# The added-up output of the first stretch is copied out of its bank by VectorE, one block later

## What was changed

The copy of the bank goes from ScalarE to VectorE. For blocks 0 to 6 it stands between `sums` and `turned_back` of the next block; for block 7 it stands at the end of that block, in `close`, ahead of `frac` of the second stretch. TensorE waits for the new semaphore `v_at` where it waited for `a_at`.

```diff
@@ tensor: wo and add
                     if j == 0:
-                        t_.wait_ge(a_at, 8)
+                        t_.wait_ge(v_at, 8)
...
                 if s > 3:
-                    t_.wait_ge(a_at, s - 3)
+                    t_.wait_ge(v_at, s - 3)
@@ vector
+            def at_out(s):
+                v.wait_ge(t_ad, 2 * s + 2)
+                v.tensor_copy(AT[:, s * 512:s * 512 + 512], PJ4[s % 4]).then_inc(v_at, 1)
+
             def close(k, s):
                 if k == 0:
+                    if s == 7:
+                        at_out(7)
                     return
...
+                    if k == 0 and s > 0:
+                        at_out(s - 1)
                     turned_back(k, s)
@@ scalar
-            def at_out(s):
-                s_.wait_ge(t_ad, 2 * s + 2)
-                s_.activation(AT[:, s * 512:s * 512 + 512], PJ4[s % 4], AF.Copy).then_inc(a_at, 1)
-
...
-                        if s > 0:
-                            at_out(s - 1)
                         for b in ((1,), (2, 3), (4, 5), (6, 7), (), (), (), ())[s]:
                             rotor(b, s + 2)
...
                     if k == 0 and s == 7:
-                        at_out(7)
                         for i in range(8):
                             sign(i)
```

More of the change, by code:

```diff
@@ L292, in build_program @@
         t_kr, t_v, t_tr, t_ad = sem("t_kr"), sem("t_v"), sem("t_tr"), sem("t_ad")
-        a_at = sem("a_at")
+        v_at = sem("v_at")
         t_wo, t_ff, t_vv, t_q, t_k = sem("t_wo"), sem("t_ff"), sem("t_vv"), sem("t_q"), sem("t_k")
```

## The computation

```python
# layer a (T = 2048, 16 heads of 64), x already normed
k_real = x @ Wk;  v = x @ Wv
k = exp(1j * k_real * 10)
rotors = exp(1j * t * freqs)
out_pos   = real(cumsum(v * rotors) * conj(rotors)) / sqrt(t + 1)
k_shifted = roll(k, 1) with row 0 set to 0
out_assoc = real(cumsum(v * conj(k_shifted)) * k) / sqrt(t + 1)
x = x + (out_pos * gate[:, 0] + out_assoc * gate[:, 1]) @ Wo
# then: x + norm(x) @ sign(w).T,  x + attention(norm(x)),  x + norm(x) @ sign(w).T
```

## Baseline

| what | value |
|---|---|
| time, median of 3 executions | 974.73 us (973.57 to 977.42) |
| profiled execution: its own time, its span | 971.91 us, 970.4 us |
| PE / VectorE (DVE) / ScalarE (ACT) busy over the span | 807.6 / 617.8 / 602.8 us |
| 40 to 60 us of the span: PE / DVE / ACT busy | 12.30 / 15.51 / 18.99 us |
| 60 to 80 us | 14.24 / 17.39 / 18.64 us |
| 80 to 100 us | 7.94 / 17.72 / 16.17 us |
| 100 to 120 us | 12.88 / 18.13 / 12.90 us |
| copies of line 1354 (8 of them), first to last start | 574 to 597 ns each, 51.6 to 115.3 us |

### Profiler output for the unedited kernel

One profiled execution on the slowest core, in us unless ns is written; L12 is line 12 of the kernel. 1 busy time (PEld: TensorE's weight loads), 2 busy tenths in 40 slices (PEclk: granted clock), 3 DMA queues, 4 the chain that ended last, 5 costly groups with the idle time before them and its releaser, 6 DMA issues.

```text
span 970.4 us, 14647 instructions; the slowest of 8 cores (963.0 to 970.4 us)
## 1 busy us (share of the span) xinstructions
PE 807.6 (83%) x4128; PEld 343.4 (35%) x4128; DVE 617.8 (64%) x986; ACT 602.8 (62%) x841; POOL 200.3 (21%) x345
## 2 busy tenths in 40 slices
PE   1765597868998889987798899988898889988976
PEld 1221233324443344433333344433333333333333
DVE  6789969867798877989419954465325522552254
ACT  3599554554475654743245576678887888888810
POOL 2002102122011220111015411161213213430010
PEclk9887797888999979999899999999999999999999
DMA  8959545388572849727889304320221012000102
GB/s 212 220 93 205 86 174 87 120 260 153 149 212 94 267 131 153 199 89 211 258 232 318 108 7 158 105 104 6 77 91 35 12 48 91 37 2 33 48 8 87
DMA packets 43006, 120.81 MB, mean 124 GB/s; under 512 B 3504, under 2 KB 22960, under 8 KB 39728
## 3 DMA queue, kind: packets, MB, share of 16 engines
q1 hardware_dynamic: 32528, 105.19, 33.3%
q0 software_dynamic: 10400, 14.68, 11.2%
HBM read 97.32 MB, written 39.32 MB: 141 GB/s over the span
## 4 chain that ended last, share of the span: by engine, by line
PE 52%; DVE 16%; ACT 13%; issue 11%; DMA 4%; POOL 2%; DVEq 1%; ACTq 0%; SPq 0%; POOLq 0%
PE PTR L651 12%; PE PJB L875 9%; PE PKV L644 6%; PE PJA L644 5%; ACT XNS L1465 4%; PE PJA L651 4%; PE PJB L644 4%; PE PJB L651 3%; DVE R L990 3%; PE PTR L644 3%; PE PKV L852 3%; PE PJA L852 3%; DMA X<-x 2%; DMA q_s<-R 2%; DVE X L1167 1%
## 5 line engine op out<-in xcount | busy, mean ns | idle before, releaser
L1465 ACT ACTIVATE XNS<-PKV 128x1024 bf16<-128x1024 f32 x128 | 130.5, 1020 | 48.2 <-PE PKV L852 44.9
L875 PE MATMUL PJB<-XNS,R 128*128 128x512 bf16 (+3 forms) x640 | 143.7, 347 | 9.9 <-DVE X L1168 9.4
L644 PE MATMUL PKV<-R 128*128 128x512 bf16 x512 | 128.2, 407 | 17.7 <-DVE R L968 12.6
L607 POOL TENSOR_SCALAR_AFFINE_SELECT XNS<-XNS 128x256 bf16<-128x256 bf16 x128 | 53.7, 434 | 267.5 <-ACT XNS L1465 240.2
L651 PE MATMUL PTR<-RING,XNS 128*128 128x512 bf16 x384 | 95.0, 380 | 4.8 <-DVE XNS L1200 2.8
L1465 ACT ACTIVATE XNS<-PJA 128x1024 bf16<-128x1024 f32 x96 | 98.1, 1022 | 0.0
L875 PEld LDWEIGHTS PJB<-XNS,R 128*128 128x128 bf16 x640 | 59.3, 97 | 77.5 <-issue 22.0
L644 PEld LDWEIGHTS PKV<-R 128*128 128x128 bf16 x512 | 52.2, 103 | 89.2 <-issue 38.3
L659 PE MATMUL PTR<-IDENTB,LNB 128*128 128x128 bf16 x512 | 43.7, 236 | 45.9 <-DVE LNB L1057 25.8
L852 PE MATMUL PKV<-R 64*128 64x512 bf16 (+1 forms) x320 | 59.0, 364 | 11.9 <-ACT XNS L1465 10.6
L651 PE MATMUL PJA<-RING,XNS 128*128 128x512 bf16 x192 | 53.3, 440 | 18.3 <-DVE X L1075 11.2
(11 more groups left out here) (132 smaller groups left out, 1407.3 us busy)
## 6 DMA issues: line engine op xcount, KB each, us to landing
X<-x SPq DMA_DIRECT2D x16, 512.0 KB, 9.4
RING<-wsg_s SPq DMA_DIRECT2D x4, 2048.0 KB, 10.4
x_s<-X SPq DMA_DIRECT2D x12, 512.0 KB, 3.0
RING<-woa_s SPq DMA_DIRECT2D x3, 2048.0 KB, 17.8
RING<-wvb_s SPq DMA_DIRECT2D x3, 2048.0 KB, 11.1
RING<-wq_s SPq DMA_DIRECT2D x3, 2048.0 KB, 12.3
RING<-wkb_s SPq DMA_DIRECT2D x3, 2048.0 KB, 9.4
RING<-x_s SPq DMA_DIRECT2D x12, 512.0 KB, 3.4
```

The lines of the kernel that those rows point to most:

```text
L607: g.affine_select(pb, pb, [[0, 2], [1, 128]], ALU.is_ge, 0.0, base=0, channel_multiplier=-1).then_inc(p_sel, 1)
L644: ins = t_.matmul(out, w[:, i * 1024 + c0:i * 1024 + c0 + 128], src[:, i * 512:i * 512 + 512], start=(i == 0), stop=(i == 7))
L875: ins = t_.matmul(PO2[h][:, q0:512], VS[kt // 4][:, va + h * 64:va + h * 64 + 128], pb[:, h * 512:h * 512 + nq], start=(i == 0), stop=(i = ...
L1465: s_.activation(pb, ps[:], AF.Exp, scale=0.125).then_inc(a_exp, 1)
```

## On the chip

Run time stayed within half a per cent, down by 0.33%.

With the change the kernel takes 971.58 us (median of 11 executions, 968.77 to 975.41) against 974.73 us; the ratio is 0.9967, 95% interval 0.9951 to 0.9982. That is 3.2 us less (1.8 to 4.8): less than 0.5%, but clear of the noise, and more than twice the gain that was forecast. Ratios and their intervals are formed from executions in the chip's faster state alone, which the medians are not, so a ratio can differ a little from the quotient of two medians.

The account below looks back on a forecast made before the run. First stretch bound by ScalarE to about 67 us, then by VectorE's chain; its last block ends 0.4 us later, Wo starts 1.5 us sooner, 1.2 us of that reaching the end: 973.5 us, range 970.5 to 976.5.

Parts of the forecast that it names:

- Where the gain comes from: Last copy: VectorE copies at once instead of ScalarE behind second-stretch sines, so Wo starts 1.5 us sooner.
- the first seven copies: Blocks 0 to 6, copies 0 to 6 on VectorE: last block ends about 0.4 us later than before.
- The size of the sooner start: Product with Wo: 113.3 + 0.4 + 0.7 + 0.1 gives about 114.5 against 116.03, so 1.5 us sooner.
- The last block was to end 0.4 us later: End of first stretch: copies 0 to 6 together delay its last block by about 0.4 us.
- The stretch up to block 5 was to gain 0.4 us: First stretch's early blocks: copies 0 and 1 gain 1.0 us on ScalarE, copy 2 loses 0.6 on VectorE.
- block 5 to block 7: Block up to 84.47: ScalarE sheds 0.48, VectorE takes 0.6 into its 0.92 us wait; about 0.4 gained, next block even.
- the two copies after it: Copies 5 and 6, where VectorE alone sets the pace: 1.2 us lost.
- TensorE's products were taken at their old length: From Wo's start, sooner by 1.5 us, TensorE is busy without a break to about 137 us; no clock term.
- Behind TensorE's products there is room: Second stretch's frac, sines and eight sign passes come 1 to 2 us later, with room behind TensorE's products.
- the rival by which it would lengthen the whole kernel to 976.6 us: Second stretch held up: added 0.4 and some 1.5 us of frac's delay reach the end; no separate chance given.
- How much of the gain reaches the end: Whole kernel: 1.2 us of Wo's 1.5 us sooner start reach the end, 0.1% of the time.

## Looking back

### Why the prediction held in direction and range, and missed most of the gain

The measured time, 971.58 us, lies in the forecast range of 970.5 to 976.5 us, and the likeliest time was 973.5 us: 1.2 us of gain were forecast, 3.2 us came.

**The main cause.** VectorE copies the last bank as soon as the four matmuls that add up its block end, where ScalarE got to it only behind three sine passes for the second stretch. TensorE's product with Wo, four products of 16 matmuls that wait for all eight copies, starts 1.10 us sooner (mean of 8 cores), and TensorE's idle gap ahead of it shrinks from 2.75 to 0.94 us. With the long gap the granted clock fell from 2.4 to 1.2 GHz on all 8 cores, inside the gap on three and up to 1 us behind its end on five; with the short one it stayed up on 6 of 8, so the first product took 3.87 us in place of 5.54, 1.67 us less. Together the four products end 2.77 us sooner, and the total is 3.2 us less. With the last copy alone on VectorE the kernel took 970.13 us (ratio 0.9954); with only the other seven there 977.17 us (1.0024); with all eight there but Wo held back to its old start 974.48 us (1.0005). The kernel before was run again beside these three: 975.18 us for the first two, 974.48 us for the third.

**Where the gain comes from: right as to the copy.** The forecast put it on the last copy and Wo's sooner start, and expected the first seven copies to cost slightly more than they save, 0.4 us. The two kernels that split the change show both signs. The price was larger: 0.63 us at the end of the first stretch and 2.3 us in the total.

**The size of the sooner start: somewhat high.** 1.5 us were forecast, 1.10 came. The last block was to end 0.4 us later; with only the first seven copies moved it ended 0.63 us later, and with the whole change the last adding matmuls started 0.71 us later. The rest is the gap itself, 0.94 us where 0.8 were reckoned. The stretch up to block 5 was to gain 0.4 us and gained nothing (36.08 against 36.05 us): the third copy cost its 0.58 us there, and VectorE also stood idle for 0.31 us ahead of a product of the same block, on all 8 cores, with no other engine shown as the cause. What that wait is stays open. From there on VectorE went as forecast: block 5 to block 7 gained 0.54 us (0.4 forecast), and the two copies after it cost 1.2 us, as forecast.

**The step that failed: TensorE's products were taken at their old length.** The sum moved the start of Wo by 1.5 us and let the products behind it run as before. But the row of the profile before on which it rested said 6.26 us for the 16 matmuls of the first product, which is 0.39 us each, where the next 16 took 3.62 us. That first product ran largely at half clock behind an idle gap, and the change shortens just that gap. This missing term is worth 1.67 us at the end of the first product. By itself, with TensorE fed unused matmuls in the gap and nothing moved, it took the first product to 3.45 us on all cores and the total to 973.57 us (ratio 0.9989, interval 0.9976 to 1.0002). A second pair, with the first seven copies moved, gave 1.0009 with the unused matmuls and 1.0024 without. So the clock is worth an estimated 1.1 to 1.5 us of the 3.2 in the total, and neither pair alone is clear of the noise. What is left, about 2 us, falls to the sooner start; no run measured that alone.

The Trainium skill, "TensorE: Matmul & The Clock Gate", section "What's actually happening", states that the array's clock is gated between 1.2 and 2.4 GHz by how busy TensorE has been of late, and that the point of change shifts from run to run. The trace agrees with the first: in this stretch it shows just these two levels, and with TensorE fed in its gap the clock stayed up on all 8 cores. On the second it shows a spread from core to core: behind one and the same gap of 0.94 us six cores kept full speed and two didn't, and with 2.75 us, in the kernel before, the fall came 1.4 us ahead of Wo's start on one core and 1 us after it on another. One profile of each kernel can't show the shift from run to run.

**"Behind TensorE's products there is room": right.** Frac, VectorE's first step of a block, came 2.25 us later in the second stretch's first block (1 to 2 forecast, so a little more than that) and 1.40 us later in its second, since ScalarE's eight sign passes start behind the sines. In the third it came 2.77 us sooner, just as the products end. The room was larger than the forecast took it to be: it had TensorE busy without a break to about 137 us, and the trace before has it so to 143.2 us. The delay reached nobody, and the rival by which it would lengthen the whole kernel to 976.6 us is ruled out.

**How much of the gain reaches the end: forecast 1.2 of 1.5 us.** With the change all of it does: 2.77 us at the end of the products, 2.87 us at the second stretch's Wo, 3.2 us in the total. In the two pairs that differ by the clock alone, 1.23 of 2.10 us arrived there in one and 2.60 of 1.82 us in the other, which shows how rough such a mean of 8 cores is. Later stretches have gaps and clock falls of their own, which differ from core to core; how they pass on or swallow a microsecond wasn't followed.

### What to carry to other kernels

Split a move of several like instructions by what each one's consumer waits for: here one of eight copies stood on the path and paid for all, and the other seven alone cost 2.3 us. When a change shortens an idle gap of TensorE, read the clock behind the gap first: compare the length of the first group of matmuls with that of the next like one, for a first group that runs at half speed can be worth more than the gap. An engine whose queue is empty at the moment the data is ready beats one that is faster at the job: VectorE takes 0.67 us for this copy and ScalarE 0.58, and the gain came in spite of it.

### What the runs showed of the hardware

- The granted clock fell on 8 of 8 cores with a gap of 2.75 us (in two kernels) and on 8 of 8 with one of 2.26 us. With 0.94 us it fell on 2 of 8 cores with the whole change and on 1 of 8 with the last copy alone. With 0.17 us, TensorE being fed in between, it fell on none of 8, in two kernels.
- The fall need not come inside the gap. With 2.75 us in the kernel before it came inside on three cores and in the first microsecond of the next product on five; with 2.26 us on three and five too.
- What TensorE did ahead of the adding matmuls goes with it. In the kernel before, the three cores that fell inside the gap had 0.55 to 0.79 us of idle time there, and the other five show none. With Wo held back the three had 1.58 to 1.72 us, the five 1.16 or 1.17. With the whole change the two cores that fell had 1.49 and 1.59 us, the six others 1.16 or 1.17; with the last copy alone the one that fell had 0.76 us, the seven others show none. No run changed that idle time by itself, so that it decides stays an argument.
- A product of 16 matmuls of 128x512 at such a fall took 4.8 to 6.3 us to the next matmul against 3.45 us, so one short gap cost up to 2.9 us on a core.
